# Three edits in a four-layer graph network on one core: fixed sum regions and batched targets in the first layer, leading words fetched in 18 pieces, a ring of six for the relation rows

**Profile.** One profiled execution on the slowest core, in us unless ns is written; L12 is line 12 of the kernel. 1 busy time (PEld: TensorE's weight loads), 2 busy tenths in 40 slices (PEclk: granted clock), 3 DMA queues, 4 the chain that ended last, 5 costly groups with the idle time before them and its releaser, 6 DMA issues.

```text
span 9791.8 us, 148708 instructions
## 1 busy us (share of the span) xinstructions
PE 5881.1 (60%) x46808; PEld 4498.4 (46%) x46879; DVE 2645.2 (27%) x5985; ACT 1603.6 (16%) x3420; POOL 3344.2 (34%) x3295
## 2 busy tenths in 40 slices
PE   4444433576766666788533333532323499999998
PEld 3222221222222222288332323332323399999998
DVE  4000000344444444322422222322222411111112
ACT  1111111011233344200211111111111000000000
POOL 1444455433333333100166566266565300000000
PEclk7555555555555555599756656755655599999999
DMA  5111113411222222144222222422222366666665
GB/s 219 41 41 40 38 44 56 50 42 48 53 53 58 58 62 62 18 161 161 92 63 64 55 63 57 112 56 58 59 63 56 79 198 199 198 199 199 198 200 168
DMA packets 531551, 915.44 MB, mean 93 GB/s; under 512 B 223435, under 2 KB 365788, under 8 KB 530220
## 3 DMA queue, kind: packets, MB, share of 16 engines
q1 hardware_dynamic: 285688, 621.27, 20.7%
q0 software_dynamic: 104896, 162.89, 8.2%
q10 hardware_dynamic: 140646, 128.06, 4.2%
HBM read 705.38 MB, written 205.67 MB: 93 GB/s over the span
## 4 chain that ended last, share of the span: by engine, by line
PE 51%; issue 19%; another core or an unknown queue 18%; DVE 6%; ACT 3%; DMA 2%; DVEq 1%; ACTq 1%; POOL 0%; SPq 0%; POOLq 0%
PE bank L1311 24%; PE bank L1194 9%; PE bank L1178 5%; PE bank L1265 4%; PE bank L1047 2%; DMA relation_table<-staged_records 1%; PE bank L1336 1%; PE bank L1329 1%; DVE edge_sums L1723 1%; PE bank L1109 1%; PE bank L1112 1%; ACT staged_records L808 1%; PE bank L1097 1%; DVE onehot L1642 1%
## 5 line engine op out<-in xcount | busy, mean ns | idle before, releaser
L709 POOL DMA_INDIRECT rows<-relation_table,staged_rows x1664 | 1687.6, 1014 | 2035.1 <-DMA staged_rows<-table_rows_of_tiles 1545.1
L1194 PE MATMUL bank<-staged_records 128*128 128x448 f16 x2304 | 1066.3, 566 | 634.8 <-issue 588.3
L1311 PE MATMUL bank<-own_term,h_transposed 128*128 128x192 f16 x16464 | 1378.3, 247 | 105.7 <-DVE own_term L1838 98.0
L1311 PEld LDWEIGHTS bank<-own_term,h_transposed 128*128 128x128 fp8e4 x16464 | 1364.9, 98 | 107.2 <-issue 106.4
L709 POOL DMA_INDIRECT rows<-node_table,records_in x832 | 897.2, 1078 | 1411.3 <-DMA records_in<-rec_dst 1128.5
L694 POOL DMA_INDIRECT rec_dst<-staged_records,staged_record_rows x781 | 753.3, 965 | 919.0 <-ACT staged_record_rows L817 536.3
L1311 PE MATMUL bank<-own_term,staged_records 128*128 128x192 f16 x12348 | 1032.4, 246 | 0.0
L1311 PEld LDWEIGHTS bank<-own_term,staged_records 128*128 128x128 fp8e4 x12348 | 1020.0, 98 | 0.0
L1723 DVE TENSOR_TENSOR edge_sums<-edge_sums,bank 128x96 f32 x1664 | 421.3, 253 | 1989.8 <-PE bank L1265 1474.0
L1194 PEld LDWEIGHTS bank<-staged_records 128*128 128x128 f16 x2304 | 239.9, 104 | 1417.6 <-issue 1389.8
L1675 DVE TENSOR_SCALAR staged_records<-column_numbers,table_rows_of_tiles,source_column 128x896 f16<-128x896 f16 x1152 | 602.7, 523 | 722.8 <-PE bank L1194 587.9
(11 more groups left out here) (300 smaller groups left out, 4997.3 us busy)
## 6 DMA issues: line engine op xcount, KB each, us to landing
h_transposed<-edge_counts SPq DMA_DIRECT2D x280, 784.0 KB, 4.2
staged_records<-edge_counts SPq DMA_DIRECT2D x210, 784.0 KB, 4.2
h_transposed<-edge_counts_T SPq DMA_DIRECT2D x56, 784.0 KB, 4.2
rec_dst<-records_in SPq DMA_DIRECT2D x80, 520.0 KB, 8.6
records_in<-rec_dst SPq DMA_DIRECT2D x104, 400.0 KB
edge_counts_T<-staged_records ACTq DMA_DIRECT2D x343, 112.0 KB
staged_records<-edge_counts_T ACTq DMA_DIRECT2D x49, 784.0 KB
edge_counts<-staged_records ACTq DMA_DIRECT2D x49, 784.0 KB
```

The source lines that it names most:

```text
L709: pool.indirect_dma_start(out=rows[:, g, j, 0:D], out_offset=None, in_=source, in_offset=at(ap=index(g, j), axis=0)).then_inc(gathered[g], 16)
L1194: last = nc.tensor.matmul(psum[:, bass.ds(at + j * BANK, HALF)], place_oh[i], code_oh[i][:, j * HALF:(j + 1) * HALF], start=False, stop=Tr ...
L1311: last = nc.tensor.matmul(banks[j][:, 0:2 * D], slots[c][:, at:at + P], z[:, c * SB + i, :], start=(c == 0 and i == 0), stop=(c == SG - 1 ...
```

**Starting point.**

| | us |
|---|---|
| median of 3 runs | 9681.38 (9676.89 to 9699.11) |
| profiled execution | 9793.55 |
| its span | 9791.8 |
| PE, DVE, ACT, POOL busy | 5881, 2645, 1604, 3344 |
| sorting, to the first message sum | 0 to 1756 |
| first layer without pairs (8 slots) | 1756 to 1849 |
| first layer with pairs (96 slots) | 1850 to 4073 |
| the two transforms | 4745 to 4824, 6250 to 6331 |

**Computes.**

```python
msg  = relu(h[src] + edge_attr @ We + be)          # layer 0
aggr = segment_sum(msg, dst)                       # then a two-stage MLP with batch norm
...
# layer 1: two graph convolutions, 1/sqrt(degree) on both sides
# layer 2: two relation layers, transformed[etype, src] summed by dst, over in-degree
# layer 3: ten propagation steps, w = 1/sqrt(deg_row * deg_col)
for _ in range(10):
    out = segment_sum(out[col] * w, row) * 0.9 + h * 0.1
```

**Patch.** On PE, `message_sums` writes each of a slot's eight tiles to a fixed region of banks 4 and 5, each started anew, with no register; `pair_targets` reads six cells and twelve banks in two loads a slot, ahead of the message sums; `pair_sums` waits once for two pairs, for the second one's `pair_ready` and the second one's cell. On DVE, `keep_sums` with its branches becomes `add_sums`: each tile is added to `acc_and_n` in SBUF, 97 columns a block, as the relation layers do. The five operations that made `tile_bank` go; `acc_and_n` is cleared ahead of the loop, and `acc` for later layers in their own code. The leading words come in 17 pieces of 48 tiles and one of 16, each issued ahead of a round's records and waited for one round at a time; the loops are no longer split in three, DVE's into two (17 and 7 rounds). `rel_st` has six buffers, four of them in the memory of `rows`.

```diff
@@ SP
-            lo = 0
-            for i, (_, hi) in enumerate(PHASES):
-                sp.dma_start(idx_all[:, lo:hi, :], rec_tiles[:, lo:hi, 0:4]).then_inc(idx_all_in[i], 16)
-                lo = hi
-            with sp.Fori(0, ROUNDS - 1) as it:
+            load_words(0, PIECE)
+            with sp.Fori(0, PIECES - 1) as it:
+                sp.wait_ge(idx_all_in, it * 16 + 16)
+                load_words(it * PIECE + PIECE, PIECE)
                 for g in range(SLOTS):
                     load_records((it + 1) * SLOTS + g, g)
...
@@ relation rows
-        rel_st = stage_flat[:, 0:2 * RELS * D].rearrange("p (s w) -> p s w", s=2)
+        REL = 6
+        rel_st = [stage_flat[:, i * RELS * D:(i + 1) * RELS * D] for i in range(2)] \
+            + [flat[:, i * RELS * D:(i + 1) * RELS * D] for i in range(REL - 2)]
@@ PE
             def message_sums(g, G):
-                at = values_of(pe, tile_bank, G * GT, 1, 4 * BANK, 6 * BANK)[0]
...
-                    nc.tensor.matmul(psum[:, bass.ds(at, RS)], onehot[:, g % 2, j * P:(j + 1) * P], rows[:, g, j, :],
-                                     start=False, stop=True, skip_group_check=True).then_inc(rows_free, 1)
-                    if j + 1 < GT:
-                        at = values_of(pe, tile_bank, G * GT + (j + 1), 1, 4 * BANK, 6 * BANK)[0]
+                    nc.tensor.matmul(message_sum(j), onehot[:, g % 2, j * P:(j + 1) * P], rows[:, g, j, :],
+                                     start=True, stop=True).then_inc(rows_free, 1)
+            def pair_targets(G):
+                return (values_of(pe, pair_q, G * PAIR_RING, PAIR_RING, 1, CELLS + 1),
+                        values_of(pe, pair_at, G * (2 * PAIR_RING), 2 * PAIR_RING, 0, 2 * BANK))
+            def pair_sums(k0, q, at):
                 for k in range(2 * PAIR_RING):
                     i = k % PAIR_RING
-                    pe.wait_ge(pair_ready, k0 + k + 1)
-                    pe.wait_ge(cells_free, q)
-                    pe.sem_inc(begun, 1)
+                    if k % 2 == 0:
+                        pe.wait_ge(pair_ready, k0 + k + 2)
+                        pe.wait_ge(cells_free, q[k // 2])
+                        pe.sem_inc(begun, 1)
...
-                    if k + 1 < 2 * PAIR_RING:
-                        q, at = pair_target(k0 + (k + 1))
@@ DVE
-            def keep_sums(G):
...
-                for j in range(GT):
-                    with dve.If(of[j + 1] != of[j + 2]):
...
+            def add_sums(G):
+                of = values_of(dve, tiles_dst, G * GT + PADT, GT, 0, NB - 1)
                 dve.wait_ge(rows_free, G * GT + (GT + SLOTS * GT))
+                for j in range(GT):
+                    dve.wait_ge(sums_kept, G * GT + (j + 1))
+                    a = acc_and_n[:, bass.ds(of[j] * RS, RS)]
+                    V.tensor_tensor(a, a, message_sum(j), ALU.add).then_inc(sums_kept, 1)
+            with dve.Fori(0, PIECES) as it:
+                chain.enter(it, 2)
+                dve.wait_ge(idx_all_in, it * 16 + 16)
+                edge_codes(it * PIECE, PIECE)
+                pair_round(it)
+                chain.leave(PIECES)
```

More of the change, by code:

```diff
@@ L78 @@
 LAG = 2
-PHASES = ((4, 192), (8, 576), (12, T))
+PIECE = 2 * PAIR_RING * SLOTS
+PIECES = T // PIECE
 TAKE = PAIRS // 3
-assert E // P + NB + (SG - 1) * NB <= PAIRS and sum(r for r, _ in PHASES) + LAG == ROUNDS
+assert E // P + NB + (SG - 1) * NB <= PAIRS and PIECES <= ROUNDS - LAG
 assert (ROUNDS - LAG) * SLOTS * 2 * PAIR_RING == PAIRS and CELLS % 2 == 1
-assert all(t >= min(T, 2 * PAIR_RING * SLOTS * sum(r for r, _ in PHASES[:i + 1])) for i, (_, t) in enumerate(PHASES))
 TURNS = -(-NB // 4)
@@ L139, in build @@
         h = sb("h", [P, W])
-        acc = sb("edge_sums", [P, W])
+        acc_and_n = sb("edge_sums", [P, NB * RS])
+        acc = acc_and_n[:, 0:W]
         tab = sb("own_term", [P, W])
@@ L398, in build @@
         pairs_known = sem("pairs_known")
-        idx_all_in = [sem(f"idx_all_in{i}") for i in range(len(PHASES))]
+        idx_all_in = sem("idx_all_in")
         pair_ready = sem("pair_ready")
@@ L455, in build @@
         rel_b = sem("rel_b")
-        rel_out = [sem(f"rel_out{j}") for j in range(2)]
+        rel_out = [sem(f"rel_out{j}") for j in range(REL)]
         t_ps = sem("t_ps")
@@ L728, in gather_relations @@
             def gather_relations(l, first):
[L729 to L730 removed]
+                for j in range(REL):
+                    pool.wait_ge(rel_out[j], 16 * (((l + 1) * NB + REL - 1 - j) // REL))
                 gather_all(table_rel, first)
@@ L1636, in _ @@
             then(V.tensor_copy(place_no[:, :], places[:, 0:P]))
-            then(V.memset(psum[:, 0:6 * BANK], 0.0))
+            then(V.memset(psum[:, 0:4 * BANK], 0.0))
+            then(V.memset(acc_and_n[:, :], 0.0))
+            dve.sem_inc(sums_kept, 1)
             dve.sem_inc(pairs_known, 1)
@@ new lines, in edge_codes, with pair_round @@
+            def edge_codes(lo, n):
+                word = [idx_all[:, bass.ds(lo, n), w] for w in range(4)]
+                code = src_col[:, bass.ds(lo, n)]
+                then(V.scalar_tensor_tensor(code, word[0], float(P), word[2].bitcast(F32), ALU.mult, ALU.add))
+                then(V.scalar_tensor_tensor(code, word[3].bitcast(F32), -float(P * NB), code, ALU.mult, ALU.add))
+            def pair_round(r):
+                for g in range(SLOTS):
+                    G = (r + LAG) * SLOTS + g
+                    add_messages(r + LAG, g)
+                    pair_onehots(r * (SLOTS * 2 * PAIR_RING) + g * (2 * PAIR_RING))
+                    records_read(G)
+                    add_sums(G)
@@ L1707, in _ @@
             dve.wait_ge(cells_free, CELLS + 2)
-            dve.wait_ge(sums_kept, NB)
+            dve.wait_ge(sums_kept, T + 1)
+            then(V.tensor_copy(deg["dst"][:, :], acc_and_n[:, :].rearrange("p (b w) -> p b w", w=RS)[:, :, D]))
             def sum_edges(first, places_of):
-                then(V.memset(acc[:, :], 0.0))
                 def slot_onehot(it, g):
@@ L1806, in relation_layer @@
                 dve.sem_inc(hT_in, 1)
+                then(V.memset(acc[:, :], 0.0))
                 projected(2 + l, tab, None, bias2[:, l, :])
```

96 lines of the change are left out of this document (35 added, 61 removed).

**Forecast.** PE's register loads and waits between pairs were taken to bound the pair loop, with DVE close behind. Savings of 553 (pair loop), 34 (ahead of it) and 20 us (relation ring), 607 in all, from 9681.4 gave 9074 us; range 8950 to 9340.

**After the run.** Run time went down by 4.4%.

| | before | changed |
|---|---|---|
| median of the runs, us | 9689.75 (9676.89 to 9699.11, 4 runs) | 9260.60 (9240.52 to 9280.52, 4 runs) |
| ratio | | 0.9558 (95% interval 0.9533 to 0.9583) |
| profiled execution, us | 9793.55 | 9280.52 |

The change makes the kernel 429 us faster, 4.4%. I had forecast 9074 us, 607 less; 9260.6 lies in the range of 8950 to 9340, and 187 us above the point. So I compare ratios, and stages of profiles from chips of the same pace.

A forecast was written before the change was run, and what follows sets the result against it.

The forecast's parts named there:

- the stall ahead of the loop: DVE's 36.3 us wait at the pair tables, read as code behind the words' runs: 32 us less, 4 us left.
- the coupling: Pair loop: PE waits for ACT one pair early at half of 343 cells; 64 us, 0.7 us a slot.
- PE's gap is the loads: Pair matmuls: register loads cause the 0.5 us gaps; without them a pair takes 0.75 us instead of 1.44.
- Rival A: Pair matmuls: the gap stays with the waits, 1.1 us a pair, 18.6 us a slot, 9190 us; chance 0.18.
- DVE is the next bound: Pair loop after the change: DVE is last with 16.7 us a slot, PE needs 12.8 us plus two loads.
- The jump back ... 0.9 us a slot: DVE at a round's end: waits exceed those inside a round by 3.7 us, so 0.9 us a slot.
- rival C: Pair loop: ACT's whole service is exposed at cells ending inside a two, 325 instead of 64 us, 9335; chance 0.12.
- rival B: First layer's pair loop: PE's clock rises to 2.4 GHz, DVE alone is left, 9007 us; chance 0.15.
- Ahead of the loop: Before the first layer's pairs: stall 32 us less, `tile_bank` operations 6.2 less, clearing 4.0 more; together 34 us less.
- Transforms: The two relation transforms, 79 and 81 us: with six buffers 10 us less each, 20 us together.
- Rival D: Loop's end: each of 18 pieces of words holds up code by 36.3 us, 653 us in all, 9727; chance 0.03.
- I take the same difference: Whole kernel: the 607 us less, worked out on the profiled execution of 9793.55 us, taken from the runs' median 9681.4.

The follow-up runs named there:

- the second profile: The changed kernel run once more, unaltered, on another chip: 9268.35 us, ratio 0.9577 to the kernel before.
- the variant that leaves this part as it was, the variant with batched loads: The kernel before with only the batched loads of pair targets and waits for two pairs at once: 9371.52 us, ratio 0.967.
- the two three-cell kernels: Changed kernel with three cells and POOL's first gather held: words in pieces 9169.45 us, words in one fetch with their two operations once 9162.87 us.
- the first comparison: The changed kernel with the leading words in one fetch and their two operations once, against the changed kernel: 9306.62 us, ratio 0.9495.

**Why the prediction came out as it did.**

The sign was right, the range held the time, and DVE is the next bound as forecast. One term failed outright (32 us for the stall ahead of the loop), one was too small (the round's end), and one had about the right size by luck (the coupling).

- **PE's gap is the loads: right.** The gaps between pairs went with the loads, came back with them and stayed away when only the waits came back, and 1.2 us of the message sums too (3.70 us; 4.89 before, 3.75 predicted). Rival A falls: pairs run by eights without a gap, and the gaps of twos that remain in an early slot are DVE's pace.
- **DVE is the next bound: right.** A clean slot takes 16.02 us, where the sum without loop's end and coupling was 15.7: 0.3 us a slot, 31 us in all. The missing 0.3 us are seams, mostly the 0.5 to 0.6 us ahead of the additions, which read their eight registers there.
- **"The jump back ... 0.9 us a slot": undersized.** With the two operations I had 1.03 us a slot, 4.2 us a round. An early round's last slot took 5.8 us more than a clean one (21.8 against 16.0), so 1.6 us x 24 = 38 us were missing. The pieces do lengthen the gap, from 2.9 to 5.1 us, which I had priced at nothing.
- **The coupling: size near by luck, wrong mechanism.** I had 64 us for PE's waiting a pair early. It is worth 10 to 30 at most; but ACT and PE take turns on two cells, which a third one removes, for 77 us. That is rival C's mechanism, ACT's service exposed, at a fraction of the 325 us that C gave it. C's sign, more than 130 us of idle time of L1204 named after ACT, would have missed it: the name stands at 44 us, and the rest is in the 276 us of "issue".
- **The clock: rival B's condition came true, its price did not.** The clock rose from 0.50 to 0.71 (0.74 in the early half). The Trainium skill, "TensorE: Matmul & The Clock Gate", section "HAM oscillation", would have PE fast while its gaps stay short. The traces do not bear that out here: before, PE was never idle for more than 3.7 us at a time and the clock stayed at 0.50; now it is idle for longer than that 61 times in the second profile, up to 11.1 us, and the clock is higher. What changed with it is that pairs run by eights and more without a gap; that this is the reason is not shown. The coupling term did not go with the clock, since it was ACT's, and B's 9007 us were missed by more than my own number.
- **Ahead of the loop: the step that failed.** "I count 32 us" rested on reading the stall as code behind the words' 106,496 runs. With a seventeenth of the runs it stayed, with all of them in one fetch it stayed too (49.64 us). The rows held a first hint against it: PE's tables were ready at 1683.1 us, and the first fetch of words was issued only at 1685.8. What cuts it short is a pause of POOL's indirect DMAs; what DVE waits for stays open. Even the 6.2 us of the five operations did not come out: DVE goes on 63.0 us behind its wait for ACT in both kernels, so it waits 49.5 in place of 43.3 us. Only the 4.0 us of clearing remained, so 34 us of gain were about none: on the faster chips the first pair matmul comes at 1841.8 us, and at 1837.4 us in the variant that leaves this part as it was.
- **Transforms: right direction, low.** 15.5 and 17.5 us in place of 10 each. "PE busy 69.3 us" was no floor: without waits the same 49 blocks take 63.5 us, and DMA went to 292 GB/s. The ring is worth 37 us.
- **Rival D falls.** No gap of tens of us at the loop's end; a piece costs 3 us at most. The Trainium skill, "DMA: Bandwidth & Descriptors", section "Bandwidth", advises batching instead, and I had 30 us by an estimate from the page's roughly 2 us a DMA; the same working gives 34 us for one fetch in place of 18. The runs are no clear answer: 7 us between the two three-cell kernels, 50 to 69 in the first comparison, which scattered.

The sum: against the stage of 1670 us stand 1770 (100 us more), ahead of it 34 us, the ring gives 17 back: 117 of the 187 us. Of the remaining 70 us, 8 are the kernel before itself, whose median was 9681.4 us when I forecast and 9689.75 us with the result. Most of the others I brought in by setting a sum made on a trace of the slower chip against runs of the faster ones: "I take the same difference" was itself a step, and the 112 us between trace and median should have warned that the trace's 2223 us might be 40 to 50 us shorter where the runs were made. From the stages of the variant with batched loads (1837 us to the first pair, 5676 us behind the last) and 9690 in all, the stage before would there be some 2175 us. That is an estimate, not seen in a trace, and it leaves some 15 us unexplained.

**What to carry to other kernels.**

When two engines of a loop are nearly equally long, their parts of a change are not terms to be added: either alone took 318 and 332 us, both together 429. Look for what comes third (here the loop's end, and two engines taking turns on two buffers), and read it from slot lengths over the whole stage, early and late apart, before believing a mean. A wait that the trace can't name should not be credited to the nearest DMA: find what starts and stops with it, and hold that back for one run. And two traces are too few for such a search: a distance that agreed in two (34.4 and 34.5 us) ran from 21.9 to 40.8 us over nine, while the distance from the end of DVE's wait for ACT agreed within 0.2 us in all nine.

**What the runs showed of the hardware.**

- DVE stood still for 43 to 50 us ahead of the first layer in all nine profiles in which POOL's indirect DMAs (0.94 us each at a pitch of 1.25 us) paused for no more than 5.7 us, and went on 8.6 to 9.3 us after the last of them in the five in which the pause was longer. It stood still for 30 us at another place when the gathers were moved there. The DMA share meanwhile was 0.49 (1660.7 to 1706.2 us of the changed kernel's second profile). The Trainium skill, "Runtime: NRT & Kernel Launch", section "Instruction fetch mechanics", calls the fetch of code mostly hidden; no run here shows whether this stall is a fetch, and the only packet of q8 ends 2.5 us into it.
- Two register loads and two waits on PE have a pitch of 1.44 us, the same at both clock levels; the waits without the loads have none (eight pairs in 4.29 us). Behind message sums without loads the first four pairs came in 2.87 us.
- A wait that PE resumes from 0.2 us after ACT's ACTIVATION_READ_ACCUMULATOR is listed as "issue" more often than as ACT in the changed kernel: 276 us of "issue" fell to 79 with a third cell.
- The same kernel took 9690 to 9691 us on two chips and 9790 us on a third.
